# Sparse graph attention: a node's own edge taken out of the gathered edge list, and residuals taken one tile a step

**Trace summary.** How to read it: one execution, slowest core, us unless ns; L and a number is a source line. 1 busy time by engine, 2 the same in 40 slices (tenths; PEclk the granted TensorE clock), 3 DMA queues, 4 the chain that set the end, 5 groups by cost and what they waited for, 6 DMA issues and landing times. The chain is left out here.

```text
span 374.4 us, 5377 instructions
## 1 busy us (share of the span) xinstructions
PE 312.1 (83%) x1827; PEld 194.1 (52%) x1836; DVE 269.5 (72%) x653; ACT 168.2 (45%) x366; POOL 200.9 (54%) x168
## 2 busy tenths in 40 slices
PE   1899699999999989879969466498898899999860
PEld 1345455556546458765657243245554565565620
DVE  7969886787889767244778474778766989885851
ACT  1777636877777765411251430242333415236311
POOL 5478788887878830040001487888887886200210
PEclk9999879999999999898979858599999999999995
DMA  7920392345443212353000277565666656401052
GB/s 269 320 109 3 120 351 89 143 133 130 161 131 99 88 44 61 114 141 147 29 31 24 45 182 210 135 191 177 175 202 175 181 164 162 126 5 39 5 226 77
DMA packets 27146, 48.79 MB, mean 130 GB/s; under 512 B 10479, under 2 KB 11524, under 8 KB 27114
## 3 DMA queue, kind: packets, MB, share of 16 engines
q1 hardware_dynamic: 17188, 26.58, 22.4%
q0 software_dynamic: 8192, 18.96, 18.7%
q10 hardware_dynamic: 1734, 2.86, 2.1%
HBM read 37.08 MB, written 11.71 MB: 130 GB/s over the span
## 5 line engine op out<-in xcount | busy, mean ns | idle before, releaser
L426 POOL DMA_INDIRECT got<-in_adj,eidx x79 | 97.3, 1231 | 30.6 <-issue 23.8
L1689 POOL DMA_INDIRECT g_G<-node_records,nbr x64 | 88.0, 1375 | 21.5 <-issue 19.4
L2001 PE MATMUL Zg<-g_G,g_slots 128*128 128x512 f32 x128 | 59.9, 619 | 6.1 <-DVE g_G L1846 6.1
L2001 PEld LDWEIGHTS Zg<-g_G,g_slots 128*128 128x128 f32 x128 | 25.3, 200 | 34.0 <-issue 30.5
L1846 DVE TENSOR_TENSOR g_G<-g_G,g_wgt 128x3072 f32<-128x3072 f32 (+2 forms) x12 | 36.0, 2997 | 0.6 <-ACT g_wgt L1745 0.6
L1731 ACT ACTIVATE g_o<-MPg,bias 128x256 f32<-128x256 f32 (+1 forms) x28 | 12.7, 458 | 39.3 <-PE MPg L1966 39.3
L699 PE MATMUL FY<-xmid,near 128*128 128x512 bf16 x99 | 25.1, 406 | 0.0
L1700 POOL TENSOR_TENSOR stat<-stat,g_half 128x8 f32<-128x8 f32 (+2 forms) x3 | 3.2, 1080 | 40.5 <-DVE stat L1870 40.5
L709 PE MATMUL FY<-nodes,natural 128*128 128x512 f32 x44 | 22.0, 637 | 2.1 <-ACT natural L472 1.4
L699 PE MATMUL FY<-xlo,near 128*128 128x512 bf16 x99 | 22.8, 379 | 0.0
L699 PE MATMUL FY<-mlpn,near 128*128 128x512 bf16 x90 | 21.2, 379 | 1.8 <-ACT ybuf L513 1.4
(11 more groups left out here) (344 smaller groups left out, 641.6 us busy)
## 6 DMA issues: line engine op xcount, KB each, us to landing
adjt<-in_adj SPq DMA_DIRECT2D x10, 677.0 KB, 5.0
node_records<-recb SPq DMA_DIRECT2D x10, 264.0 KB, 2.9
adj_x_rows<-ybuf ACTq DMA_DIRECT2D x10, 256.0 KB, 3.5
x_rows<-nodes SPq DMA_DIRECT2D x10, 256.0 KB
g_x<-x_rows SPq DMA_DIRECT2D x10, 256.0 KB, 3.6
nodes<-in_x SPq DMA_DIRECT2D x2, 1024.0 KB, 8.2
out<-g_x SPq DMA_DIRECT2D x1, 2048.0 KB
got<-in_adj,eidx POOLq DMA_INDIRECT x79
```

What stands on the lines that cost most here:

```text
L426: nc.gpsimd.indirect_dma_start(out=got[:, e:e + 1], out_offset=None, in_=adj.rearrange("a (b k) -> (a b) k", k=1), in_offset=bass.Indirect ...
L1689: nc.gpsimd.indirect_dma_start(out=G[t % 3][:, c, :], out_offset=None, in_=v["rec_dram"], in_offset=bass.IndirectOffsetOnAxis(ap=nbr[:, t, ...
L2001: last = nc.tensor.matmul(Z[:, t % 2, :], slots[t % 2][:, c, :], G[t % 3][:, c, 0:D], start=(c == 0), stop=(c == chunks(t) - 1))
```

**Starting point.**

- median of 3 runs: 377.9 us (374.76 to 378.87)
- the profiled execution: its time, its span: 378.02 us, 374.4 us
- granted TensorE clock over the span: 0.929
- third stage: 211 us to the end
- PE busy 245 to 255 / 275 to 285 / 315 to 325 us: 8.50 / 10.00 / 9.87 us of 10
- DVE busy in the same: 6.54 / 7.59 / 9.49 us of 10
- ACT busy in the same: 3.28 / 2.40 / 4.46 us of 10
- POOL busy in the same: 8.26 / 8.48 / 5.23 us of 10

**Reference program.**

```python
x = layernorm(x + L0(x, adj, ...))          # edge-matrix attention on up to 128 slots, not touched here
x = layernorm(x + L1(x, adj, ...))          # the third stage computes this one

def L1(x, adj, W, a1, a2, W1, b1, ...):     # N = 1354 nodes, 8 heads of 64, D = 512
    Wh = einsum('nf,hfd->hnd', x, W)
    e = leaky_relu((Wh @ a1)[:, :, None] + (Wh @ a2)[:, None, :], 0.2)
    att = softmax(where(adj > 0, e, NEG))   # adj: about 4 neighbours a node, and always itself
    h = elu(att @ Wh)                       # heads side by side: [N, 512]
    out = relu(h @ W1.T + b1)               # 512 -> 256
    out = relu(out @ W2.T + b2)             # 256 -> 128
    out = relu(out @ W3.T + b3)             # 128 -> 256
    return out @ W4.T + b4                  # 256 -> 512
```

**Change tried.** A node's own edge no longer enters the list: the key of column = row is zero, so the list holds neighbours alone, and CT falls from 6 to 5 (the last tile from 4 chunks to 3). The own row comes by a plain DMA on SyncE's queue, is weighted on ScalarE by eight activations of 128x64, and is added on VectorE before the division; its weight is added to the denominator. The diagonal of adj is read by two element-wise DMAs at the end of the second stage. Residuals move from two tiles every other step to one tile a step, and in even steps TensorE's `to_slots` moves behind the second layer and the flip.

```diff
-CT = 6
-CLAST = -(-(LAST * CT + P - LAST) // P)
+CT = 5
+CLAST = -(-LAST * CT // P)
...
+            loops = adj.rearrange("a b -> (a b)")[0:N * N:N + 1]
+            sp.wait_ge(padded, 2)
+            sp.dma_start(loop[:, 0:NFULL], loops[0:NFULL * P].rearrange("(t p) -> p t", p=P),
+                         allow_slow_non_contiguous=True).then_inc(late_in, 16)
...
-            numbers(revn[:, :], [[-1, N]], GONE)
+            numbers(keyat[:, :], [[-1, MID + N]], GONE + MID)
+            pool.wait_ge(numbered, KEYS)
+            nc.gpsimd.affine_select(out=keyat[:, MID:MID + P], in_=keyat[:, MID:MID + P], compare_op=ALU.not_equal,
+                                    fill=0.0, base=0, pattern=[[-1, P]], channel_multiplier=1).then_inc(numbered, 1)
...
+            numbers(tilebase[:, :, :], [[P, NT], [0, KMAX]])
...
+            def load_own(t):
+                if t >= 2:
+                    sp.wait_ge(self_ready, t - 1)
+                rows = width(t)
+                sp.dma_start(own_rows[t % 2][0:rows, :], v["rec_dram"][t * P:t * P + rows, 0:D]).then_inc(own_in[t % 2], 16)
...
+            def weigh_own(t):
+                act.wait_ge(own_in[t % 2], 16 * (t // 2 + 1))
+                act.wait_ge(wself_ready, 1)
+                if t >= 2:
+                    act.wait_ge(h_ready, t - 1)
+                for h in range(HEADS):
+                    last = nc.scalar.activation(hself[t % 2][:, h * DK:(h + 1) * DK], own_rows[t % 2][:, h * DK:(h + 1) * DK],
+                                                ACT.Identity, scale=wself[:, t, h:h + 1])
+                last.then_inc(self_ready, 1)
...
                 if 1 <= s < NT:
-                    weights(s + 2, s, 0, CT)
+                    weights(s + 3, s, 0, CT)
+                if 1 <= s <= NT:
+                    weigh_own(s - 1)
...
-                    nc.vector.reciprocal(rden[(t - 1) % 2], SB[:, 96:104])
+                    r = rden[(t - 1) % 2]
+                    link(TT(r, SB[:, 96:104], wself[:, t - 1, :], ALU.add))
+                    link(nc.vector.reciprocal(r, r))
...
-                TT(hs[t % 2].rearrange("p (h d) -> p h d", h=HEADS), Z[:, t % 2, :].rearrange("p (h d) -> p h d", h=HEADS),
-                   rden[t % 2].rearrange("p (h d) -> p h d", d=1).to_broadcast([P, HEADS, DK]), ALU.mult
+                dve.wait_ge(self_ready, t + 1)
+                link(TT(hs[t % 2], Z[:, t % 2, :], hself[t % 2], ALU.add))
+                full = hs[t % 2].rearrange("p (h d) -> p h d", h=HEADS)
+                TT(full, full, rden[t % 2].rearrange("p (h d) -> p h d", d=1).to_broadcast([P, HEADS, DK]), ALU.mult
                    ).then_inc(h_ready, 1)
...
+            ws = wself[:, :, :]
+            link(TT(ws, own[:, :, 0:HEADS], own[:, :, HEADS:], ALU.add))
+            link(STT(ws, ws, 0.2, ws, ALU.mult, ALU.max))
+            link(TT(ws, ws, srcm[:, :, HEADS:], ALU.subtract))
+            TS(ws, ws, 0.0, None, ALU.min).then_inc(args_ready, 1)
             weigh(2, 0, EARLY, CT)
             weight_parts(0)
+            dve.wait_ge(exp_ready, 3)
+            TT(ws, ws, loop[:, :].rearrange("p (t h) -> p t h", h=1).to_broadcast([P, NT, HEADS]), ALU.mult
+               ).then_inc(wself_ready, 1)
+            dve.wait_ge(wself_ready, 1)
...
-                done = GROUPS[(s - 5) // 2] if s % 2 and s >= 5 else GROUPS[-1] if s == NT + 3 else ()
+                done = {NT: (6, 7), NT + 2: (8, 9), NT + 3: (10,)}.get(s, (s - 5,) if 5 <= s < NT else ())
...
                     g = (s - 4) // 2
-                    if s < NT:
-                        to_slots(s + 1)
                     if g >= 0:
                         second_layer(g)
                     if 2 <= s < NT + 2:
                         flip(s - 2)
+                    if s < NT:
+                        to_slots(s + 1)
                     if g >= 0:
                         third_layer(g)
```

More of the change, by code:

```diff
@@ L75, in program @@
         owner = sb("owner", [P, NT, CT])
+        loop = sb("loop", [P, NT])
         eidx = sb("eidx", [EROWS, ECOLS], I32)
@@ L129, in dense_all @@
         qk = sb("d_qk", [P, 2 * FT * NP])
-        work = sb("d_work", [P, 3 * CT * REC])
+        work = sb("d_work", [P, 3 * (CT + 1) * REC])
         v = dict(v)
@@ L200, in front @@
         "slotT", "wcat", "bias", "ident", "before", "ones", "b4bc"))
-    stat, esd, nbr, owner, eidx, lones, colsum = (v[k] for k in (
-        "stat", "esd", "nbr", "owner", "eidx", "lones", "colsum"))
+    stat, esd, nbr, owner, eidx, lones, colsum, loop = (v[k] for k in (
+        "stat", "esd", "nbr", "owner", "eidx", "lones", "colsum", "loop"))
     W = KMAX + 2
@@ L225, in front @@
         rest = [sb(f"rest{k}", [P, D]) for k in range(2)]
-        keys, revn = sb("keys", [P, N]), sb("revn", [P, N])
+        MID = 1280
+        keys, keyat = sb("keys", [P, N]), sb("keyat", [P, MID + N])
         number, dist = sb("number", [P, CT * P]), sb("dist", [P, CT * P])
@@ L253, in front @@
         w_jobs = [([wcat[:, t, c * P:(c + 1) * P] for t in range(FT)], wturned[:, c, :]) for c in range(FT)]
-        MID = 1280
         offd = sb("offd", [P, MID + N], BF16)
@@ L282, in front @@
         dg1, scale, epsrow, dev, nwt = (sb(n, [P, NT]) for n in ("dg1", "scale", "epsrow", "dev", "nwt"))
+        tilebase = sb("tilebase", [P, NT, KMAX])
+        moved = dist[:, 0:NT * KMAX].rearrange("p (t k) -> p t k", t=NT)
         summed, lone, degree = sb("summed", [P, NT]), sb("lone", [P, NT]), sb("degree", [P, NT])
@@ L305, in front @@
         y_out = [S(f"y_out{k}") for k in range(2)]
-        (wcat_in, b4_in, bias_in, rel_in, x1_out, wq_in, qkb_in, w_in, padded, absent_set, ident_set,
+        (wcat_in, bias_in, rel_in, x1_out, wq_in, late_in, w_in, padded, absent_set, ident_set,
          ident_done) = (S(n) for n in (
-            "wcat_in", "b4_in", "bias_in", "rel_in", "x1_out", "wq_in", "qkb_in", "w_in", "padded",
+            "wcat_in", "bias_in", "rel_in", "x1_out", "wq_in", "late_in", "w_in", "padded",
             "absent_set", "ident_set", "ident_done"))
@@ L311, in front @@
             "index_done", "gathered", "numbered", "hi_ready", "rest_ready", "mid_ready", "lo_ready", "code_ready"))
-        REVN, ROWNUM, NUMBER, NUMS, SLOTNUM, RANKNO = range(1, 7)
+        KEYS, KEYAT, ROWNUM, NUMBER, NUMS, SLOTNUM, RANKNO, TILEBASE, COLUMNS = range(1, 10)
         (flipped, near0_ready, key_ready, keys_used, sorted8, struck, kept, count_ready, spanned,
@@ L374, in _ @@
             load_adj(2)
-            sp.dma_start(b4bc[:, :], v["b4"].rearrange("(a d) -> a d", a=1).to_broadcast([P, D])).then_inc(b4_in, 16)
+            sp.dma_start(b4bc[:, :], v["b4"].rearrange("(a d) -> a d", a=1).to_broadcast([P, D])).then_inc(w_in, 16)
             load_adj(3)
@@ L381, in _ @@
             for n, dst in (("bq", bqrow), ("bk", bkrow)):
-                sp.dma_start(dst[:, :], v[n].rearrange("(a d) -> a d", a=1).to_broadcast([P, D])).then_inc(qkb_in, 16)
+                sp.dma_start(dst[:, :], v[n].rearrange("(a d) -> a d", a=1).to_broadcast([P, D])).then_inc(late_in, 16)
             store_x1(0)
@@ L390, in _ @@
             store_record(3)
+            loops = adj.rearrange("a b -> (a b)")[0:N * N:N + 1]
+            sp.wait_ge(padded, 2)
+            sp.dma_start(loop[:, 0:NFULL], loops[0:NFULL * P].rearrange("(t p) -> p t", p=P),
+                         allow_slow_non_contiguous=True).then_inc(late_in, 16)
+            sp.dma_start(loop[0:LAST, NFULL:NT], loops[NFULL * P:N].rearrange("(p a) -> p a", a=1),
+                         allow_slow_non_contiguous=True).then_inc(late_in, 16)
             store_x1(NT - 1)
@@ L398, in _ @@
                     sp.dma_start(dst, src).then_inc(w_in, 16)
-            sp.wait_ge(w_in, 64)
-            sp.wait_ge(b4_in, 16)
+            sp.wait_ge(w_in, 80)
             sp.wait_ge(x1_out, 16 * NT)
@@ L434, in rows_of @@
                     bounds_check=N - 1, oob_is_err=False).then_inc(done, 16)
+            pool.wait_ge(kept, NT)
+            numbers(keys[:, :], [[-1, N]], GONE)
             pool.wait_ge(idx_ready, 1)
@@ L899, in _ @@
             link(nc.vector.memset(ell[:, :, :], 0.0))
-            link(nc.vector.memset(ell[64:P, NFULL, 0:1], float(GONE)))
-            link(nc.vector.memset(allsum[64:P, NFULL:NT], float(GONE)))
+            nc.vector.memset(loop[64:P, NFULL:NT], 1.0).then_inc(padded, 1)
+            link(nc.vector.memset(allsum[64:P, NFULL:NT], 0.0))
             link(nc.vector.memset(degree[64:P, NFULL:NT], 0.0))
@@ L941, in neighbours @@
                     dve.wait_ge(kept, t)
-                STT(keys[0:rows, :], adjt[t % 2][0:rows, :], 0.0, revn[0:rows, :], ALU.is_gt, ALU.mult,
+                at = MID - t * P
+                STT(keys[0:rows, :], adjt[t % 2][0:rows, :], 0.0, keyat[0:rows, at:at + N], ALU.is_gt, ALU.mult,
                     accum_out=allsum[0:rows, t:t + 1]).then_inc(key_ready, 1)
@@ L1041, in row_degrees @@
                 link(TS(adjrow, adjrow, 1.0, None, ALU.is_equal))
```

(79 more changed lines are left out.)

**Forecast.** GpSimd's gathers bound the third stage's first two tiles, then TensorE nearly full from about 250 us with VectorE close behind. Gains of 4.2, 2.5, 1.5 and 0.8 us sum to 9 us: 369 us, range 363.5 to 374.5.

**After the run.** The kernel now needs 4.3% less time.

The changed kernel takes 360.2 us (median of 4 runs, 358.28 to 362.84), the kernel before 377.3 us in the same comparison: a ratio of 0.9573, 95% interval 0.9519 to 0.9626. The profiled execution took 358.28 us with a span of 356.7 us and a mean granted clock of 0.930.

A forecast was written before the change was run, and what follows sets the result against it.

The forecast's parts named there:

- the removed chunk: Whole kernel: 11 of the 64 chunks go, sparing TensorE about 1.0 us a tile and GpSimd about 1.3 us per gather.
- what a gather costs and how long gathers matter: Third stage: GpSimd needs about 1.3 us per gathered chunk and sets only the first two tiles.
- the early tiles: First tiles of the third stage: up to five gathers, 6.5 us, are lost, but VectorE's chain leaves 2.5 us.
- one middle tile: Third stage: each of seven middle tiles gains 0.6 us, 4.2 us together.
- half of TensorE's gain taken off for VectorE: Middle tiles: VectorE, some 20 us per two tiles, level with TensorE, so 0.6 us a tile, 4.2 us over seven.
- The stall of 2.31 us: Third stage at 291 us, behind gathers that came late: shrinks by 1.5 us.
- The last tile: End of the third stage: the last tile gives 0.8 us.
- the strongest way to a slower kernel: ScalarE's eight own-row activations delay TensorE: 17 us added, 384 us, if most exposed; slower by over 1% had chance 0.04.

**Why the prediction was wrong.**

The direction was right, the size was not: 9 us were forecast, and 17.1 us came by the medians; by the two profiles 15.8 us of it lie in the third stage.

**The main cause** is the removed chunk, as the forecast had it: 15.1 of the 15.8 us come from the shorter list. With the shorter list and its own-row path alone, the residuals and TensorE's order put back, the third stage took 147.9 us; it took 163.1 us before and 147.3 us with the whole change. In the kernel before, the gathers held the stage from its start at 211 us to 285 us: the chain followed back from the end runs through nothing but gathers there. It holds the gathers of seven tiles; one less in each, at 1.7 us, would be 11.9 us by estimate, and the first Zg matmul of tile 6 came 83.6 us into the stage before and 71.2 us into it after. Putting parts back shows which engine then holds the changed kernel. Up to tile 4 the chunk's gather, product and matmuls each add time: put back one by one they cost 4.3, 2.4 and 1.9 us there, all at once 7.8 us, and the change had gained 7.6 us. From tile 4 to 10 TensorE sets the pace of the changed kernel, busy for 19.85 of 19.85 us in a pair of tiles; the extra matmuls alone or all three parts cost 5.2 us there, where the change had gained 9.3.

**The step that failed first: what a gather costs and how long gathers matter.** The forecast priced a gather at 1.3 us, let gathers hold the stage for its first two tiles only, put TensorE in charge from 250 us on, and booked 2.5 us for the early tiles. But the gathers held the kernel before up to tile 6, and the mean of one gather was 1375 ns and about 0.3 us of issue time lay between two, which makes 1.7 us; 1.3 us is the spacing of the short ones only. GpSimd's timeline of the kernel before, the last two gathers of tile 4 and the first five of tile 5:

```profile
256.39 3.78 POOL L1689 DMA_INDIRECT g_G<-node_records,nbr  x1 [0.30 <-issue]
260.47 1.00 POOL L1689 DMA_INDIRECT g_G<-node_records,nbr  x1 [0.30 <-issue]
261.78 1.00 POOL L1689 DMA_INDIRECT g_G<-node_records,nbr  x1 [0.31 <-issue]
263.08 1.00 POOL L1689 DMA_INDIRECT g_G<-node_records,nbr  x1 [0.30 <-issue]
264.39 1.00 POOL L1689 DMA_INDIRECT g_G<-node_records,nbr  x1 [0.30 <-issue]
265.69 1.00 POOL L1689 DMA_INDIRECT g_G<-node_records,nbr  x1 [0.31 <-issue]
267.00 3.76 POOL L1689 DMA_INDIRECT g_G<-node_records,nbr  x1 [0.30 <-issue]
```

Five follow each other at 1.3 us, and then comes one of 3.8 us. Six gathers so took 267.00 - 256.39 = 10.6 us, and this is the time that lay between VectorE's waits for them, up to 285 us. Ahead of tile 4 the change gave 58.91 - 51.35 = 7.6 us where the forecast had 3.1 (2.5, and 0.6 for one middle tile). That a gather had a price of its own was shown by one more gather a tile into a spare buffer: the third stage grew by 6.5 us. The Trainium skill says in "Perfetto Trace Analysis", section "DMA Instruction — SWDGE (GPSIMD)", that such an instruction's end in the profile is the end of descriptor generation and not of the data's movement. The trace agrees in that the short gathers of the kernel before last 1.0 us and their data land later, 3.9 us after the issue (median).

**The second step that failed: half of TensorE's gain taken off for VectorE.** The forecast added up VectorE's busy time, some 20 us for two tiles, found it level with a TensorE that would need 20, and took 0.6 us a tile instead of 1.0. TensorE's 20 us was right (19.85), but VectorE had room: it was busy for 55.2 of the 59.1 us of tiles 4 to 9, 18.4 us for two tiles. Two tiles fell from 22.16 to 19.85 us where nothing but TensorE held them, 1.16 us a tile: 0.86 from the Zg matmuls, 0.15 from the score matmuls, and some 0.2 us from the new order and the spread residuals (two tiles took 20.25 us without them). Without the own row's addition and seven of its eight activations two tiles still took 19.85 us, so both are hidden there. The warning in the step was sound all the same: 0.7 us a tile more on VectorE made two tiles take 20.21 and 21.43 us. VectorE stood just below the edge, and the forecast charged it as if it stood above. Over tiles 4 to 9 the change gave 9.3 us, and the forecast had 5.1 with the stall that follows.

**The stall of 2.31 us** ahead of tile 6 was put down to gathers that came late, which was right. It went altogether, where 1.5 us had been booked: tiles 4 and 5 took 24.64 us where the next pair took 22.16, and in the changed kernel both pairs take 19.85.

**The last tile** was to give 0.8 us. The end behind tile 10 became 1.0 us longer instead (35.8 to 36.8 us). TensorE's timeline of the changed kernel shows a wait there that had not been priced:

```profile
319.91 2.74 PE L2072 MATMUL Zg<-g_G,g_slots 128*128 128x512 f32 x6
323.98 0.66 PE L2062 MATMUL TRg<-ident,g_enc 128*128 128x128 f32 x4 [1.33 <-DVE g_enc L1919]
```

The last tiles' way from Zg through the own row's addition, the division and elu lies open, as there are few matmuls left to cover it. Without the addition and seven of the activations the wait was 0.48 us and this part took 35.7 us. But with the own row kept and the old order put back it took 35.9 us, so the own row and the new order make it longer only together.

**ScalarE**, named as the strongest way to a slower kernel, did not come through. The activations cost more than estimated (332 ns each in the mean, 2.0 us for eight, which overlap, against the 0.2 us each and 1.7 us a step of the forecast), but leaving out seven of the eight together with the addition saved only 2.7 us, none of it between tiles 4 and 10. Two sums in that warning were off as well: eight times 0.2 us are 1.6 us, and 17 us on top of the forecast 369 make 386 us and not 384.

**What stays open.** The changed kernel with all three parts put back takes 159.4 us in the third stage, the kernel before 163.1. The order accounts for 0.7 us, and the own row, whose addition and activations the kernel before does not have, makes the gap 2.7 us wider. Some 5.7 us are then not accounted for by the runs: the score matmuls of the sixth chunk (18 instead of 15, twice a tile) and the slot masks are part of it by argument, and the gathers of the kernel before came more slowly than those of the kernel with all three parts (from the last gather of tile 2 to that of tile 6, 45.0 us against 39.5). Neither was tried by itself. From tile 4 to 10 alone the kernel before took 4.1 us more, in the stretch that holds its stall of 2.31 us. Why some gathers are long, and why the same first two stages end anywhere between 209 and 216 us, is open too; and all of these stage times come from one profile of each kernel.

**What to carry to other kernels.**

Price a stream of indirect gathers by its mean with the issue time between two, or by the distance between waits of the engine that consumes them; the spacing of neighbours in a quiet stretch leaves out the long ones. Before taking an engine for the limit because it is busy 9 us in 10, look for an engine with a wait for the same releaser once in each tile, at a constant distance, and follow the chain back from the end: it tells how long that releaser held the kernel, here up to 285 us. And when two engines come out level by the sum of their busy times, the gain may be whole and the next 0.7 us a tile dear, so test both sides of the edge instead of taking half.

**What the runs showed of the hardware.**

Most indirect gathers of 128 records on GpSimd take 1.0 us, and from the seventeenth or eighteenth on every fourth to seventh, once the ninth, takes 2.0 to 4.1 us, before the change and after it. Where GpSimd had just waited over 1 us for TensorE, the next gather was a long one every time, but of 2.0 to 2.6 us (five such waits in the two traces). What sets the long ones apart isn't shown here, and they were not expected. Eight activations of 128x64 in a row take 2.0 us on ScalarE though the profile gives 332 ns as the mean of one, since they overlap.
